# A graph network's one-hots: the row of column numbers is read from PSUM instead of SBUF

### Which function is being tuned?

```python
for l in range(2):
    hh = h @ W[l]
    rh = r_h @ Wr[l]                       # r_h: edge features, 106250 x 128
    hs = hh[src]
    e = hs @ a[:d] + (hh @ a[d:2 * d])[dst] + rh @ a[2 * d:]
    e = jnp.where(e > 0, e, 0.01 * e)
    alpha = segment_softmax(e, dst)
    agg = segment_sum(alpha[:, None] * (hs + rh), dst)
    h = relu(agg + hh @ Loop[l])
out = layernorm(x + h)
```

### What was edited?

The 128 column numbers are copied once a layer into the fourth quarter of `ps_vec`, and the one-hots of all gathered groups but the first of each layer are compared with that copy. Their wait for `dst_scored`, which stood behind the one-hots, stands ahead of them. The one-hots of the dense groups still read `column`.

```diff
+        ps_column = ps_vec[:, 3 * P:4 * P]
...
-                def hots(slot, turn):
+                def hots(slot, turn, numbers):
...
-                        ins = V.tensor_scalar(planes[:, HOT_OF[slot], t, 0:D], column[:], of_group(rel, g, t),
+                        ins = V.tensor_scalar(planes[:, HOT_OF[slot], t, 0:D], numbers, of_group(rel, g, t),
                                               None, ALU.is_equal)
...
                 def edge_vectors(l):
 
+                    V.tensor_copy(ps_column, column[:])
                     V.tensor_copy(ps_vec[:, P:2 * P], edge_vec[:, l, :]).then_inc(edge_vec_made, 1)
+                    dve.wait_ge(edge_vec_made, l + 1)
...
-                    hots(slot, turn)
+                    if first_of_all:
+                        hots(slot, turn, column[:])
+                        dve.wait_ge(dst_scored, n)
+                    else:
+                        dve.wait_ge(dst_scored, n)
+                        hots(slot, turn, ps_column)
                     dve.wait_ge(hot_made, n)
                     dve.wait_ge(rows_loaded[slot], 16 * uses(l, turn))
-                    dve.wait_ge(dst_scored, n)
...
-                    score_group(l, 0, 0, nothing, nothing, nothing, nothing, l == 0)
+                    score_group(l, 0, 0, nothing, nothing, nothing, nothing, l == 0, True)
```

More of the change, by code:

```diff
@@ L1100, in node_riders, with score_group @@
                     dve.wait_ge(riders_made, end)
-                def score_group(l, turn, slot, after_part, after_fused, before_row, after_carried, own_riders=False):
+                def score_group(l, turn, slot, after_part, after_fused, before_row, after_carried, own_riders=False,
+                                first_of_all=False):
                     g = GD + RING * turn + slot
```

### What does the profiler show before the change?

How to read it: one execution, slowest core, us unless ns; L and a number is a source line. 1 busy time by engine, 2 the same in 40 slices (tenths; PEclk the granted TensorE clock), 3 DMA queues, 4 the chain that set the end, 5 groups by cost and what they waited for, 6 DMA issues and landing times.

```text
span 2032.3 us, 37647 instructions
## 1 busy us (share of the span) xinstructions
PE 1718.8 (85%) x8563; PEld 1333.4 (66%) x8563; DVE 1473.3 (72%) x7929; ACT 845.5 (42%) x2861; POOL 1503.7 (74%) x1582
## 2 busy tenths in 40 slices
PE   2778999888987998999848887998898889898987
PEld 1556677666766776767636665777677667777776
DVE  7888778757776767775446786778677778777765
ACT  0333545344443434453313334544454445344534
POOL 7777677777777777777467777777777777777774
PEclk9878899989997998899867877989899879988998
DMA  7565455454445444444364535454545455544441
GB/s 203 138 146 144 111 148 129 106 139 117 123 110 134 130 122 112 122 112 112 94 172 117 132 101 150 118 130 111 152 124 128 105 139 135 134 116 118 115 117 40
DMA packets 352097, 254.26 MB, mean 125 GB/s; under 512 B 51839, under 2 KB 325753, under 8 KB 351865
## 3 DMA queue, kind: packets, MB, share of 16 engines
q1 hardware_dynamic: 301945, 148.64, 27.6%
q0 software_dynamic: 49920, 103.08, 21.0%
HBM read 239.78 MB, written 11.80 MB: 124 GB/s over the span
## 4 chain that ended last, share of the span: by engine, by line
POOL 48%; issue 17%; PE 15%; DVE 5%; DMA 2%; SPq 1%; ACT 1%; DVEq 0%; POOLq 0%; ACTq 0%
POOL planes L616 48%; PE ps_sum L1683 7%; PE spare L1779 2%; DMA planes<-hidden,src_idx 1%; DVE product L1117 1%; PE ps_chain L1666 1%; DVE planes L1077 1%; DVE product L1256 1%; PE ps_chain L1659 0%; PE ps_sum L1692 0%; PE ps_chain L1661 0%; PE spare L1706 0%; PE spare L1754 0%; DMA src_idx<-src 0%; PE spare L1767 0%
## 5 line engine op out<-in xcount | busy, mean ns | idle before, releaser
L1683 PE MATMUL ps_sum<-planes 128*128 128x260 f32 x3120 | 890.0, 429 | 62.7 <-ACT planes L2009 48.5
L616 POOL DMA_INDIRECT planes<-hidden,src_idx x780 | 748.4, 959 | 262.0 <-issue 235.9
L616 POOL DMA_INDIRECT planes<-features,src_idx x676 | 650.3, 962 | 211.0 <-issue 210.7
L1683 PEld LDWEIGHTS ps_sum<-planes 128*128 128x128 f32 x3120 | 627.0, 213 | 187.3 <-ACT planes L2009 79.5
L1117 DVE CUSTOM_DVE_ANT_0 product<-planes,ps_vec 128x256 f32<-128x256 f32 x1560 | 550.4, 416 | 16.0 <-PE ps_vec L1632 8.5
L2009 ACT ACTIVATE planes<-planes,alpha 128x128 f32<-128x128 f32 x1560 | 505.3, 393 | 3.9
L1077 DVE TENSOR_SCALAR planes<-column,rel 128x128 f32<-128x128 f32 x1560 | 322.8, 297 | 3.3 <-issue 2.0
L2016 ACT ACTIVATE alpha<-lowered 128x13 f32<-128x13 f32 x120 | 25.7, 214 | 472.2 <-DVE lowered L1167 472.2
L1132 DVE TENSOR_TENSOR score_raw<-score_part,planes 128x13 f32<-128x13 f32 x120 | 22.7, 190 | 191.9 <-DMA planes<-hidden,src_idx 120.1
L1659 PE MATMUL ps_chain<-shift_down,run_fwd 128*1 128x128 f32 x240 | 47.3, 280 | 126.5 <-DVE run_bwd L1142 126.3
L1147 DVE TENSOR_TENSOR_SCAN carried<-mask_row,ps_chain 1x128 f32<-1x128 bf16 x120 | 48.8, 407 | 128.8 <-PE ps_chain L1661 127.7
(11 more groups left out here) (305 smaller groups left out, 2417.2 us busy)
## 6 DMA issues: line engine op xcount, KB each, us to landing
planes<-edge_attr SPq DMA_DIRECT2D x120, 832.0 KB
planes<-hidden,src_idx POOLq DMA_INDIRECT x780
planes<-features,src_idx POOLq DMA_INDIRECT x676
src_row<-row_table SPq DMA_DIRECT2D x8, 832.0 KB
hot_edges<-edge_attr SPq DMA_DIRECT2D x8, 832.0 KB
hidden<-result SPq DMA_DIRECT2D x60, 64.5 KB
window<-x SPq DMA_DIRECT2D x60, 64.0 KB
window<-hidden SPq DMA_DIRECT2D x60, 64.0 KB
```

Source lines behind the costliest of these rows:

```text
L616: nc.gpsimd.indirect_dma_start(planes[:, X_OF[slot], t, 0:width], None, what[0:N, :], bass.IndirectOffsetOnAxis(ap=src_idx[:, slot, t:t + ...
L1683: ins = T.matmul(ps_sum[b][:, 0:S_COLS], planes[:, HOT_OF[slot], t, 0:D], added_of(slot, t), start=t == 0, stop=alone and t == K - 1)
```

### How long did it take before?

| | before |
|---|---|
| time, median of 3 | 2037.82 us |
| profiled execution: its time, its span | 2034.11 us, 2032.3 us |
| busy: PE / DVE / ACT / POOL | 1718.8 / 1473.3 / 845.5 / 1503.7 us |
| granted TensorE clock, mean | 0.893 |
| gathers (L616) from hidden, x780: busy, mean | 748.4 us, 959 ns |
| gathers (L616) from features, x676: busy, mean | 650.3 us, 962 ns |
| gathers (L616) from x, x104: busy, mean | 100.5 us, 967 ns |
| one-hots (L1077), x1560 | 322.8 us, 297 ns |
| score products (L1117), x1560 | 550.4 us, 416 ns |
| GpSimd waiting for hidden<-result, once | 24.6 us |
| chain that ended last: POOL, issue, PE, DVE | 48%, 17%, 15%, 5% |

### What was expected?

GpSimd was taken to bound the kernel, its 1560 gathers filling 1,950 of the 2,032 us span. 11 us gained on gathers less 3 us lost on VectorE gave 2,030 us, range 2,020 to 2,041.

### Faster or slower?

About level: a run takes 0.24% less time than it did.

The changed kernel takes 2033.63 us, the median of 15 runs (2028.01 to 2038.11), against 2038.42 us before (15 runs, 2035.87 to 2041.44): a ratio of 0.9976, 95% interval 0.9968 to 0.9984. It is 4.8 us faster.

What follows compares the result with a forecast made beforehand.

Steps and rivals of the forecast that it cites:

- The gain: GpSimd's gathers: their excess beside one-hots, 0.09 us a group on average in six groups, goes; 11 us over 120 groups.
- The excess of all gathers over the median: GpSimd's 1560 gathers: means of 959 to 967 ns exceed the median by 27 us together.
- The price on VectorE: VectorE's one-hots out of PSUM: about 65 ns more each, 0.85 us a group, 100 us over 120 groups.
- The sign of it: VectorE: SBUF comparisons cost 0.54 ns a column, the 256-column PSUM product starts every 0.34 us; one-hots read faster than plain rate.
- the step that failed: VectorE's 100 us extra stays under its 190 us slack; only some three groups near each layer's end exposed, 2 to 5 us.
- The price near the layers' ends: Work after the last gathers of the two layers, some three groups each, is exposed: 2 to 5 us more.
- The sum: Whole kernel: 11 us gained on GpSimd, 3 us lost on VectorE, giving 2,030 us.
- The way to the other side: Groups also building dense work: no VectorE slack, gathers wait 0.85 us in some 20 groups; 2,047 us, chance of slower 0.15.
- The reason given for the contention: VectorE and GpSimd: VectorE shares a port pair with GpSimd in its two-port mode, so gathers meeting one-hots last longer.

### Why was the prediction right, and where it missed?

**The main cause.** Reading the column numbers from PSUM makes GpSimd's gathers shorter while VectorE makes one-hots. GpSimd issues 1560 gathers one behind the other and bounds the kernel from the 14th of its 120 groups on. The gathers that met one-hots lasted 14.9 us more than their usual 0.944 us each, together; after the change nothing is left of that excess (-0.3 us, from durations rounded to 0.01 us). From the 14th to the 120th group the kernel gained 11.0 us. That is more than the 4.8 us by which it got faster: the first 13 groups, where VectorE is the bound, lost a part of it. With only the order of the waits changed and the source left in SBUF, the gathers stayed at 959 and 963 ns and the time at 2036.79 us, a ratio of 0.9994 (0.9983 to 1.0005), so it is the source that counts.

**The gain, predicted at 11 us.** It held: 11.0 us in the trace. It came from six groups that were looked at, 0.09 us each on average, times 120. That the two agree so closely is partly luck. The full sum was 14.9 us, of which some 6 us lay in five gathers of 1.46 to 2.97 us, which an average of 0.09 us a group can't stand for; and the trace shows some of the gain given back, as the gathers that meet no one-hot have 3.0 us more excess than before. (The excess of all gathers over the median, put at 27 us in the prediction, is 26.3 us by their means.)

**The price on VectorE, predicted at 65 ns a one-hot and 0.85 us a group.** Thirteen one-hots in a row took 2.68 us before and 3.45 us after (the medians over the runs of 13), so 60 ns each and 0.77 us a group. The sign of it was that comparisons in SBUF cost 0.54 ns a column more, where the product out of PSUM took 0.34 us for 256 columns, up to 1.33 ns each. The Trainium skill, "VectorE: DVE Perf Modes", section "Why PSUM operands drop a tier", says that a PSUM operand leaves float32 at the plain rate; the trace agrees, with 342 ns for 297.

**Where this price falls: the step that failed.** The prediction said that the longer one-hots are covered by VectorE's 190 us of slack, and cost only 2 to 5 us near the layers' ends. In the changed kernel they cost 0.7 us behind the last group and nothing that shows at the end of the first layer, but the kernel lost 9.8 us in the first 13 groups, which the prediction had not looked at. There VectorE has extra products for eight groups and a pass over the node table, and in the kernel before it never waits for a gather before 320 us. A wait of 191.9 us summed over 2,032 us says nothing of that stretch, in which it is zero. Nor is it true that GpSimd waited for little besides the 24.6 us at the layer's end: it stood still for 5.23 us ahead of the 14th group, until that group's row numbers were loaded. Each group's 0.77 us went into the sums, from there into the loads of row numbers, and from there into GpSimd; 12 groups times 0.77 us would be 9.3 us. Not all of the 9.8 us is shown to be this. With the source in SBUF for these 13 groups GpSimd was still 1.9 us behind at the 14th, and with the order of the waits changed and nothing else 2.0 us; so 7.9 us are the source's, and the rest may be the order's. VectorE reached the one-hots of the 13th group 10.8 us later than before, and 2.2 us later with the source in SBUF. Two kernels show the path. With four extra reductions a group on VectorE, the source being left in SBUF, GpSimd fell 8.0 us behind in those 13 groups and the kernel took 2049.31 us, a ratio of 1.0049 (1.0027 to 1.0071). With PSUM as the source everywhere but in those 13 groups, it took 2026.92 us, 0.9945 (0.9927 to 0.9962), which is 6.7 us under the changed kernel. The 6.7 us from medians are the better measure of the price, the 7.9 us being from one pair of executions. The price near the layers' ends is not refuted: the kernel with SBUF in the first 13 groups waited 2.4 us longer at the first layer's end than the kernel before, and lost 0.6 us behind its last group, 3.0 us in all in its one trace.

**The sum.** Predicted: 11 us less 3 us, and 2,030 us. Measured: 11.5 us (the kernel that spares the first 13 groups, against before, what its layers' ends cost being taken off already) less 6.7 us, and 2033.63 us. The direction and the gain's size held; the loss was sized at less than half, and looked for in another place. The 3.6 us between forecast and measurement are inside the range, which was 21 us wide and took in a gain of nothing too.

**The way to the other side.** It was that groups which also build dense work have no slack, so that longer one-hots would hold up gathers there. It did not happen: between the 14th and the 120th group GpSimd's lag behind the kernel before never grew by more than 0.7 us over a few groups. It works up to four groups ahead of the sums, which fits, but nothing was run to test this.

**The reason given for the contention** was VectorE's two-port mode, by which it shares a port pair with GpSimd. It fits this change, but it is not the only case. One-hots made by an instruction with two SBUF inputs, as slow as those out of PSUM (343 ns), gave the gathers they met an excess of 109 us and the kernel 2134.29 us, a ratio of 1.0477 (1.0454 to 1.0500). The Trainium skill, "SBUF — State Buffer", section "Who interferes with whom", says that a VectorE instruction with two SBUF inputs contends with a GpSimd instruction that reads SBUF; the runs agree for gathers that take their row numbers from SBUF.

### What carries over to other kernels?

Where GpSimd's gathers set the pace, look at what VectorE reads meanwhile, not only at how long it takes: moving one repeated source to PSUM made VectorE 91 us busier and the kernel 4.8 us faster. Do it only in the stretches where GpSimd is the bound, since slack summed over a whole span does not pay for a stretch that has none: leaving out the first 13 groups raised the gain to 11.5 us. And check the number of SBUF inputs when rewriting an instruction: a second one cost 96 us here.

### What did the runs show of the hardware?

- A two-input VectorE instruction on 128 columns (343 ns) lengthens the gathers it meets far more than a one-input comparison (297 ns): 109 us over the kernel against 14.9 us, with single gathers of 1.80 us where 0.94 is usual. In its trace 114 gathers end 0.81 to 0.83 us after a run of 13 such instructions, and they have 100 of the 109 us. In the kernel before, 18 of the lengthened gathers end so, with 2.8 us. Of the 93 gathers that start 0.25 to 1.5 us ahead of such a run's end, 85 are held so; those that start earlier in a run mostly are not, and why was not tested.
- The contention is uneven. Most gathers beside the 297 ns one-hots last 0.94 us, and of 333 only 103 were more than 0.05 us over it; five of them have some 6 of the 14.9 us.
- GpSimd's wait ahead of the 14th group, "issue" in the profile, is 5.23 us before, 8.64 us after and 6.47 us with SBUF in the first 13 groups. Its first gather starts 2.56, 2.75 and 3.53 us after SyncE issued the load of its row numbers (at 222.03, 231.65 and 222.98 us), and GpSimd's program waits for that load, so this is what released it. What held SyncE back until then was not traced.
